# A hybrid attention, mixture-of-experts and state-space kernel: 24 instead of 20 tiles of the second expert stage inside the state-space stage, expert weights loaded in rotated order, router logits computed by expert

**Trace summary.** How to read it: one execution, slowest core, us unless ns; L and a number is a source line. 1 busy time by engine, 2 the same in 40 slices (tenths; PEclk the granted TensorE clock), 3 DMA queues, 4 the chain that set the end, 5 groups by cost and what they waited for, 6 DMA issues and landing times. The chain is left out here.

```text
span 2406.3 us, 28737 instructions
## 1 busy us (share of the span) xinstructions
PE 1943.0 (81%) x8486; PEld 1090.7 (45%) x8487; DVE 1277.0 (53%) x2369; ACT 1030.4 (43%) x1821; POOL 746.3 (31%) x949
## 2 busy tenths in 40 slices
PE   2777887888888399689997979796779793299998
PEld 1344444444454256344454444454345452166665
DVE  4645555554562322206877777777767794022222
ACT  1143334334434122266775757574557471022222
POOL 0002011111111124233635545454325553044443
PEclk9689989989999699899999999998889896699999
DMA  4804134044040273455553635351245452622221
GB/s 138 158 2 106 35 75 100 32 83 93 15 106 29 67 244 51 113 164 161 156 152 117 175 113 168 117 165 53 88 139 164 122 156 71 221 47 42 45 44 24
DMA packets 173547, 249.64 MB, mean 104 GB/s; under 512 B 17872, under 2 KB 120592, under 8 KB 170256
## 3 DMA queue, kind: packets, MB, share of 16 engines
q1 hardware_dynamic: 142896, 203.64, 29.7%
q0 software_dynamic: 30528, 44.49, 9.4%
HBM read 188.21 MB, written 61.55 MB: 104 GB/s over the span
## 5 line engine op out<-in xcount | busy, mean ns | idle before, releaser
L1982 DVE TENSOR_TENSOR_SCAN ma_hs<-ma_dA,ma_dBx 128x1024 f32<-128x1024 f32 x128 | 301.6, 2357 | 0.0
L460 DVE TENSOR_REDUCE rowmax<-mx 128x1 f32<-128x384 f32 (+3 forms) x352 | 211.6, 638 | 156.0 <-PE mx L609 152.7
L388 ACT ACTIVATE probs<-sc 128x384 f32<-128x384 f32 (+1 forms) x384 | 184.1, 528 | 247.6 <-PE sc L640 245.7
L2141 PE MATMUL ma_yp<-ma_hC,cf 128*128 128x512 f32 x512 | 250.1, 611 | 0.0
L1992 DVE TENSOR_TENSOR ma_hC<-ma_hs,ma_bC 128x1024 f32<-128x1024 f32 x128 | 155.7, 1217 | 151.9 <-issue 151.5
L1313 DVE TENSOR_TENSOR f_hid<-f_gate,f_up_p 128x512 f32<-128x512 f32 x76 | 52.2, 687 | 336.3 <-PE f_up_p L1363 336.3
L607 PE MATMUL mx<-KS,QS 96*128 96x384 bf16 (+3 forms) x512 | 147.6, 336 | 69.7 <-DVE rowmax L460 62.1
L1358 PE MATMUL f_gate_p<-f_w,f_exT 128*128 x304 | 147.0, 607 | 35.6 <-DMA f_w<-in_w_dram 34.3
L1913 ACT ACTIVATE ma_dA<-ma_dt,ma_A 128x511 f32<-128x511 f32 x256 | 170.3, 715 | 0.4
L652 PE MATMUL O<-probs,V 128*32 128x512 f32 (+3 forms) x1024 | 160.1, 457 | 12.1 <-ACT probs L388 12.1
L1154 POOL DMA_INDIRECT expert_rows_f<-f_xh,f_slot_now x128 | 149.4, 1167 | 41.8 <-issue 41.8
(11 more groups left out here) (271 smaller groups left out, 3546.8 us busy)
## 6 DMA issues: line engine op xcount, KB each, us to landing
ma_tw<-in_w_dram SPq DMA_DIRECT2D x204, 512.0 KB, 4.0
f_w<-in_w_dram SPq DMA_DIRECT2D x48, 512.0 KB, 5.0
qk_parts<-parts SPq DMA_DIRECT2D x8, 1536.0 KB, 6.1
f_xin<-expert_rows_f POOLq DMA_DIRECT2D x76, 132.5 KB, 2.4
ma_txin<-expert_rows_f SPq DMA_DIRECT2D x68, 132.5 KB, 3.7
QS<-qk_parts SPq DMA_DIRECT2D x16, 384.0 KB, 8.5
KS<-qk_parts SPq DMA_DIRECT2D x16, 384.0 KB, 10.3
QS<-qk_parts SPq DMA_DIRECT2D x16, 256.0 KB, 10.8
```

The lines of the kernel that those rows point to most:

```text
L388: nc.scalar.activation(probs[h % 4][:, c0:c1], sc[n][:, 0:c1 - c0], ACT.Exp, scale=HD ** -0.5).then_inc(exp_done, 1)
L460: nc.vector.tensor_reduce(rowmax[:, i, h:h + n], mx[u % 2][:, 0:n * (i + 1) * P].rearrange("p (h k) -> p h k", h=n), AX.X, ALU.max).then_i ...
L1982: nc.vector.tensor_tensor_scan(hs[n % 2][:, :, :].rearrange(flat), dA[n % AHEAD][:, :, :].rearrange(flat), dBx[n % 2][:, :, :].rearrange(f ...
L2141: last = nc.tensor.matmul(yp[:, c, :], ident, hC[n % 2][:, c, :], start=n == 0, stop=n == NS - 1)
```

**Starting point.**

| | before |
|---|---|
| time, median of 3 runs | 2405.46 us |
| profiled execution, time | 2408.22 us |
| profiled execution, span | 2406.3 us |
| TensorE busy | 1943.0 us (81%) |
| VectorE busy | 1277.0 us (53%) |
| ScalarE busy | 1030.4 us (43%) |
| GpSimd busy | 746.3 us (31%) |
| granted TensorE clock, mean | 0.914 of full speed |
| one tile's weights in the state-space stage, 3 loads of 512 KB | 4.0 us each from issue to landing |
| last stage, first weight load issued | 2046.89 us |

**Reference program.**

```python
x = x + attention(layernorm(x))      # causal, 16 heads
x = x + ffn(layernorm(x))            # 8 experts, top 2
x = x + mamba(layernorm(x))          # h = dA * h + dBx over 512 steps, 16 states
x = x + ffn(layernorm(x))            # the same weights again

def ffn(x):                          # router_w [256, 8], w1, w3 [8, 256, 512], w2 [8, 512, 256]
    logits = x @ router_w
    top_vals, top_idx = top_k(logits, 2)
    importance = softmax(top_vals)
    gate = silu(einsum('th,ehf->etf', x, w1))
    up = einsum('th,ehf->etf', x, w3)
    expert_out = einsum('etf,efh->eth', gate * up, w2)
    return einsum('te,eth->th', combine(top_idx, importance), expert_out)
```

**Patch.** The state-space stage takes 24 tiles of the second layer. The first of the four new ones begins inside the last batch, and three behind it, their steps placed between those of the routing of the last batch on every engine; GpSimd stores one more tile ahead of that batch's scatter and three behind it. The last stage loads its weights from expert 6 on (6, 7, 0, 1, ...), and the table that gives a tile the place of its expert's weights is shifted accordingly. The logits come out by expert (8 x 512), are copied by ScalarE and turned back by four transposes; for this the batches' transposes of routed rows move ahead by one state.

```diff
-AHEAD_OF_TWO = 20
+AHEAD_OF_TWO = 24
 PAUSE = 6
+LOADED_FIRST = 6
 INSIDE = LATE + AHEAD_OF_TWO
...
+        if loaded_first:
+            then(nc.vector.tensor_scalar(self.tsum[:, :], wide[:, 0, :], float(loaded_first - E), -float(E), ALU.is_ge, ALU.mult))
+            then(nc.vector.tensor_tensor(self.tsum[:, :], self.tsum[:, :], wide[:, 0, :], ALU.add))
+            then(nc.vector.tensor_scalar(self.tile_expert[:, :], self.tsum[:, :], float(2 * E - loaded_first), None, ALU.add))
+        else:
+            then(nc.vector.tensor_scalar(self.tile_expert[:, :], wide[:, 0, :], float(E), None, ALU.add))
...
+    def logits_by_expert(self, pe, r):
+
+        pe.wait_ge(self.xT_ready, HC * (r + 1))
+        for c in range(HC):
+            last = self.nc.tensor.matmul(self.logit_bank[0:E, :], self.router[:, c, :], self.xT[:, c, :], start=c == 0, stop=c == HC - 1)
+        last.then_inc(self.by_expert, 1)
+
+    def logits_out(self, act, r):
+        act.wait_ge(self.by_expert, r + 1)
+        self.nc.scalar.copy(self.lgT[:, :], self.logit_bank[0:E, :]).then_inc(self.lgT_ready, 1)
+
+    def turn_logits(self, pe, r):
+        pe.wait_ge(self.lgT_ready, r + 1)
+        for i in range(QT):
+            last = self.nc.tensor.transpose(self.logit_bank[:, i * E:(i + 1) * E], self.lgT[:, i * P:(i + 1) * P], self.ident[0:E, 0:E])
         last.then_inc(self.routed, 1)
...
-                    sp.dma_start(w[:, e], w_dram[e].rearrange("(c p) f -> p c f", p=P)).then_inc(w_in, 16)
+                    sp.dma_start(w[:, e], w_dram[(e + loaded_first) % E].rearrange("(c p) f -> p c f", p=P)).then_inc(w_in, 16)
...
-            for i in range(added_by(tile_step(B, 0)), INSIDE):
+            held = added_by(tile_step(B, 0)) + 3
+            for i in range(held - 3, held):
+                add_rows(i)
+            way2.scatter(pool, B - 1, (B - 1) % 2)
+            for i in range(held, INSIDE):
                 add_rows(i)
             pool.wait_ge(t_stored, 16 * INSIDE)
-            way2.scatter(pool, B - 1, (B - 1) % 2)
...
                         if n == 6:
                             way2.inv_std(act, b - 1)
                             way2.normalize_by_act(act, b - 1, 1 - par)
-                        if n in (13, 14):
-                            way2.turned_out(act, b - 1, (n - 13,))
+                        if n in (12, 13):
+                            way2.turned_out(act, b - 1, (n - 12,))
                         if n == 15:
+                            way2.logits_out(act, b - 1)
                             way2.ratios(act, b - 1)
 
             act.wait_ge(setup, 1)
             schedule(act, norm, prepare, lambda: None, states)
-            for g in range(tile_step(B, 0), begins(INSIDE - 1) + 7):
-                tile_out(g)
+            def tiles_out(first, last):
+                for n in range(first, last):
+                    if tile_out(tile_step(B, n)):
+                        nc.scalar.preload_act_table_set(LN_EXP)
+
+            tiles_out(0, 2)
             way2.inv_std(act, B - 1)
             way2.normalize_by_act(act, B - 1, (B - 1) % 2)
-            way2.turned_out(act, B - 1)
+            tiles_out(2, 4)
+            way2.turned_out(act, B - 1, (0,))
+            tiles_out(4, 6)
+            way2.turned_out(act, B - 1, (1,))
+            tiles_out(6, 7)
+            way2.logits_out(act, B - 1)
+            tiles_out(7, 8)
             way2.ratios(act, B - 1)
+            tiles_out(8, 11)
 
         @block.vector
         def _(dve):
...
+            def hidden_at(n):
+                hidden(tile_at(tile_step(B, n), 1))
+
             dve.wait_ge(y_added, HC * B)
             way2.stats(dve, B - 1)
+            hidden_at(1)
+            hidden_at(3)
             way2.choose(dve, B - 1)
+            hidden_at(5)
             way2.place(dve, B - 1, (B - 1) % 2)
             way2.weigh(dve, B - 1, (B - 1) % 2)
             way2.find_pads(dve)
             dve.wait_ge(t_known, INSIDE)
+            dve.wait_ge(t_out, INSIDE)
             way2.find_tiles(dve, len(FULL_AT))
-            way2.read_tables(dve, pp)
+            way2.read_tables(dve, pp, LOADED_FIRST)
...
-                    if b >= 1 and n in (10, 11):
-                        if n == 10:
+                    if b >= 1 and n in (9, 10):
+                        if n == 9:
                             if nxt:
                                 pe.wait_ge(z_read, HC * (b + 2))
                             else:
                                 pe.wait_ge(way2.placed, b - 1)
-                        way2.turn(pe, b - 1, 1 - par, (n - 10,))
+                        way2.turn(pe, b - 1, 1 - par, (n - 9,))
+                    if b >= 1 and n == 12:
+                        way2.logits_by_expert(pe, b - 1)
                     if b >= 1 and n == 13:
-                        way2.logits(pe, b - 1)
+                        way2.turn_logits(pe, b - 1)
                     spread_c(b, par, n + 1)
                     add_up(b, par, n)
                 expert_step(tile_step(b, NS - 1))
...
+            def expert_steps(first, last):
+                for n in range(first, last):
+                    expert_step(tile_step(B, n))
+
+            expert_steps(0, 2)
             pe.wait_ge(way2.placed, B - 1)
-            way2.turn(pe, B - 1, (B - 1) % 2)
-            way2.logits(pe, B - 1)
+            way2.turn(pe, B - 1, (B - 1) % 2, (0,))
+            expert_steps(2, 3)
+            way2.turn(pe, B - 1, (B - 1) % 2, (1,))
+            expert_steps(3, 4)
+            way2.logits_by_expert(pe, B - 1)
+            expert_steps(4, 5)
+            way2.turn_logits(pe, B - 1)
+            expert_steps(5, 6)
             way2.count(pe, B - 1)
+            expert_steps(6, 8)
             way2.widen_tables(pe, pp, 2)
```

More of the change, by code:

```diff
@@ L833, in begin @@
         self.lg = sb("lg", [P, QT, E])
+        self.lgT = sb("lgT", [E, S]) if full_first else None
         self.top = [sb(f"top{c}", [P, QT]) for c in range(2)]
@@ L859, in begin @@
         self.xT_ready = sem("xT_ready")
+        self.by_expert = sem("by_expert")
+        self.lgT_ready = sem("lgT_ready")
         self.routed = sem("routed")
@@ L1065, in find_tiles, with read_tables @@
                                 ALU.mult).then_inc(self.cells_ready, 1)
-    def read_tables(self, dve, bank):
+    def read_tables(self, dve, bank, loaded_first=0):
         nc = self.nc
@@ L1076, in read_tables @@
         wide = bank[:, 288:288 + 2 * MTILES].rearrange("p (k t) -> p k t", k=2)
-        then(nc.vector.tensor_scalar(self.tile_expert[:, :], wide[:, 0, :], float(E), None, ALU.add))
+        if loaded_first:
[4 more added lines that the diff above has]
+            then(nc.vector.tensor_scalar(self.tile_expert[:, :], wide[:, 0, :], float(E), None, ALU.add))
         then(nc.vector.tensor_copy(self.tile_expert_f[:, :], wide[:, 0, :]))
@@ L1129, in logits @@
         last.then_inc(self.routed, 1)
+    def logits_by_expert(self, pe, r):
[10 more added lines that the diff above has]
+            last = self.nc.tensor.transpose(self.logit_bank[:, i * E:(i + 1) * E], self.lgT[:, i * P:(i + 1) * P], self.ident[0:E, 0:E])
+        last.then_inc(self.routed, 1)
     def count(self, pe, r):
@@ L1166, in finish_sp, with build_experts @@
         sp.wait_ge(self.pads_in, 16 * E)
-def build_experts(nc, sems, tag, cf, weights, weights_in, w_in, xs, total, tile_expert, tile_row, is_expert, stored, clear, load_next, n_tiles):
+def build_experts(nc, sems, tag, cf, weights, weights_in, w_in, xs, total, tile_expert, tile_row, is_expert, stored, clear, load_next, n_tiles, loaded_first):
     ident = cf[:, CF_ID:CF_ID + P]
@@ L1680, in load_tiles @@
                     b = begins(i) // NS - 1
-                    if b >= 1 and begins(i) % NS == 2:
+                    if 1 <= b < B and begins(i) % NS == 2:
                         keep(b - 1)
@@ L1772, in states @@
                         soft(b + 1, 1 - par)
[L1773 to L1778, removed]
+                    if tile_step(b, n) == begins(LATE):
+                        for k in range(NY - 1):
+                            known(LATE + k)
+                    if tile_at(tile_step(b, n), 6) is not None:
+                        add_rows(tile_at(tile_step(b, n), 6))
                 if b >= 1:
@@ L2245, in _, with build_ffn @@
             schedule(pe, {}, prepare, start, states)
+            def expert_steps(first, last):
+                for n in range(first, last):
+                    expert_step(tile_step(B, n))
+            expert_steps(0, 2)
             pe.wait_ge(way2.placed, B - 1)
-            way2.turn(pe, B - 1, (B - 1) % 2)
-            way2.logits(pe, B - 1)
+            way2.turn(pe, B - 1, (B - 1) % 2, (0,))
[6 more added lines that the diff above has]
+            expert_steps(5, 6)
             way2.count(pe, B - 1)
+            expert_steps(6, 8)
             way2.widen_tables(pe, pp, 2)
```

(7 more changed lines are left out.)

**Estimate beforehand.** TensorE sets the last stage's end, its first gate waiting for weight loads; GpSimd's serial stores delay the state-space stage's end. 2405.5 - 57 (23.3 tiles, 33.8 loads) + 30 added = 2378 us, range 2364 to 2392.

**After the run.** The kernel now needs 1.1% less time.

The changed kernel takes 2378.92 us, the median of 5 runs (2376.74 to 2387.38), against 2407.49 us for the kernel before in its 5 runs beside it: ratio 0.9892, 95% interval 0.9869 to 0.9915, so it is 28.6 us faster by the medians (the ratio, which weighs all runs, stands for 26 us, 20 to 32). The profiled execution took 2376.74 us, with a span of 2375.1 us.

What follows compares the result with a forecast made beforehand.

Steps and rivals of the forecast that it cites:

- main term: Start of last stage: with its expert's weights loaded first, the first gate starts 33.8 us earlier.
- the price of the four tiles: Last batch and state-space stage's end: about 4 us on TensorE, 10 us alternating routing, 12 to 13 us for three stores.
- The first tile's expert: Last stage: the new first tile is most likely expert 6's, whose load now goes first; gate about 0.4 us behind landing.
- The way to a slower kernel that was named: Last stage: first tile is expert 5's, waits for all eight loads, 14 us longer; about 2426 us; slower had chance 0.07.
- Four tiles less in the last stage: Last stage, TensorE: four tiles at 5.82 us each removed, saving 23.3 us.
- Logits by expert: TensorE in the batches: longer way to the logits adds up to 0.4 us per batch, some 3 us in seven.

**Why the prediction was right, and which of its terms were not.**

The forecast was 2378 us and the kernel took 2378.92 us. The mechanism of the main term was right, but that the sum is off by only 1 us is luck: a part of the diff worth 11.5 us was missed, and the logits (5.8 us), the price of the four tiles (2.7 us) and late rows in the last stage (about 3 us) cost together as much more than the forecast had.

The main cause of the gain is the order of the weight loads. In the last stage the first tile needs the weights of one expert late in the order, and before the change it waited for six loads of 6.8 us: 41.9 us from the first load's issue to the first matmul. With the needed expert loaded first, alone, that became 8.7 us and the kernel took 2372.08 us against 2405.68 us: 33.6 us less, where the forecast had 33.8 us. Put back to the old order inside the whole change, it took 2416.40 us, slower than the kernel before. That the other experts' weights would come in time was right too: in the traces with rotated loads the longest idle time of TensorE behind the first tile that is put down to a weight load is 0.33 us, where the others have 0.30 us without one.

- **The first tile's expert.** The forecast took it for expert 6, counting from the six loads that the old first tile had waited for. Right: with unrotated weights it waited for seven. The way to a slower kernel that was named, all eight loads awaited, did not come about.
- **Four tiles less in the last stage, 23.3 us.** Right by itself: 23.4 us between the whole change and the kernel that is like it but for these tiles. Against the kernel before the last stage gained only 20.9 us from its first gate on, since with the rotated loads some rows came late: with the rotation alone it took 317.0 us, with the three other parts together 320.1 us, and no term stood for that.
- **Their price.** Forecast were 4 us in the last batch, 10 us for routing that alternates with tiles, and 12 to 13 us for three stores behind the scatter. Measured were 3.8 us, 10.7 us (the scatter starts 40.9 instead of 30.1 us behind the last sum of batch 7) and 14.0 us (18.3 instead of 4.3 us from the end of the scatter to the next stage's first load), and the scatter itself took 0.7 us longer. So the tiles, done where TensorE would mostly idle, lose 5.9 us in the traces, where the forecast's own terms made it 3.2 us: without them the kernel took 2371.67 us, 7.3 us less (5.4 us less when each is counted from the kernel before beside it). Leaving out only the three last stores gave 2361.56 us, 17.4 us below the whole change. An idle TensorE was not a free place, because the stage ends when GpSimd's list of one-after-the-other stores and scatters ends: that list had to wait for a routing which now shared the engines with tiles, and then had three stores more.
- **Logits by expert, 3 us.** The term that was too small: alone it costs 8.8 us. The direct cost on TensorE was put at 0.4 us per batch and is 0.6, by estimate 4 us in all; what makes up the rest is open. In batch 6, TensorE's work behind a wait of 6.4 us took 1.4 us longer at a granted clock of 0.57 instead of 0.72, but in the kernel before that clock also lies between 0.56 and 0.73 from batch to batch, so this is not shown to come from the logits.
- **What the forecast lacked altogether.** The change also moves GpSimd's preparation of the row shares (the weights by which the rows of a tile are scaled) of three tiles ahead of its softplus work in batch 5. Before, TensorE waited 13.2 us there, for a ScalarE instruction that needed the first share. This move alone gave 2394.17 us, 11.5 us less. The step that failed: the forecast has no term for this part of the diff and so put it at nothing. The wait stood in the trace as ScalarE's longest idle time in that batch, 13.54 us, put down to "issue", which names no instruction.

The three parts without the tiles add up to -33.6 - 11.5 + 8.8 = -36.3 us, and together they measured 34.0 us less than the kernel before beside them; the late rows, 3 us in that trace, are of the size of the gap. The four tiles then take it back to 28.6 us.

Open is the spread of the changed kernel: three of its runs lie at 2376.7 to 2378.9 us and two at 2386.9 and 2387.4 us, and there is no trace of the longer ones. Whether the three stores would cost as much ahead of the scatter, where GpSimd stood idle for 3.3 us, was not tried.

**What to carry to other kernels.**

Where a stage must first load all its weights, load first what its first work needs and let the rest follow in the order of use; it is worth the loads that no longer stand ahead of the first matmul, here five, 33.6 us. Before work is moved into the idle time of one engine, follow it to its last step on the others: here it delayed GpSimd's scatter by 10.7 us, which had to wait for a longer routing, and ended in three serial stores, 14.0 us, on the engine that closed the stage, and the move cost more than the 23.4 us that it saved. And read each moved line of a schedule against the longest waits around it, also those put down to "issue": one such line was worth 11.5 us.

**What the runs showed of the hardware.**

GpSimd's accumulating stores to device memory took longer beside weight loads, most of them. The timeline of the kernel after, GpSimd in the last stage; the idle time in brackets is the wait for the store before:

```profile
2108.17 0.19 POOL L1268 TENSOR_TENSOR f_ex_tick<-cf 128x1 f32<-128x1 f32 x1 [4.39 <-DMA out_dram<-f_yo,f_row_id]
...
2116.35 0.19 POOL L1268 TENSOR_TENSOR f_ex_tick<-cf 128x1 f32<-128x1 f32 x1 [5.21 <-DMA out_dram<-f_yo,f_row_id]
...
2132.08 0.19 POOL L1268 TENSOR_TENSOR f_ex_tick<-cf 128x1 f32<-128x1 f32 x1 [5.12 <-DMA out_dram<-f_yo,f_row_id]
...
2136.78 0.19 POOL L1268 TENSOR_TENSOR f_ex_tick<-cf 128x1 f32<-128x1 f32 x1 [1.72 <-DMA out_dram<-f_yo,f_row_id]
```

Weight loads are issued until 2126 us (56.15 us from 2070.02), and the wait falls from 4.4 to 5.2 us to 1.7 us behind them. In the kernel before, the stores of that stage began at 2103.26 us, when the last load had been issued, and did not meet them. Loads alone do not decide it: in the kernel without the last three stores one wait among the loads was 1.77 us, beside others of 3.7 and 4.6 us. At 8 us per store GpSimd is slower than the 5.82 us of a tile, and the four buffers of rows run dry:

```profile
2132.46 0.44 PE L1375 MATMUL f_xT_p<-cf,f_xin 128*128 128x128 f32 x2 [1.27 <-DMA f_xin<-expert_rows_f]
```

With rotated loads this cost the last stage about 3 us in two traces (the whole change, and the one without the four tiles) and nothing in two others (the rotation alone, and the one without the last stores), where the waits for stores were up to 4.6 us but no tile came late. The Trainium skill, page "DMA: Bandwidth & Descriptors", section "Latency and other measured facts", gives device memory an access latency of 0.2 us on average and 2 us at high load, and names it the main part of a transfer's fixed cost. The direction agrees with the 1.7 and 5 us here; the growth in this case, about 3 us per store, is larger than that page's figure for one access.

The other is the clock behind a wait. In six batches of the kernel before, TensorE stood still for the same 6.4 us, and the granted clock of the 6 us behind it was 0.56 or 0.57 in four of them and 0.73 in two; in a second kernel with the same work in its batches it was 0.64 to 0.73. So a difference of 1 to 2 us behind such a wait, between two kernels or two batches, need not come from the change. What decides the level was not tried.
